# Second attention layer's quads: normalising behind the second mask, one tanh and gate a quad later, transposed tokens copied sooner

## The diff under test

It reorders three engines' programs and adds or removes no instruction.

- VectorE: in quads 2, 3, 4, 7 and 9 `l1_normalise` moves from before the first two masks to behind them. In quads 5 and 11 it stays where it was. The gate of the first tile's second half moves from quad 10 to quad 11, before the copies of that quad.
- ScalarE: the tanh that goes with it moves from quad 10 to quad 11. The copy of transposed reciprocals moves two exponentials later in quads 2 to 4. `own_xT_high(0)` in quad 7 moves ahead of one exponential.
- TensorE: the last quad's PV product moves ahead of the two pairs of gated transposes.

```diff
@@ TensorE
+            l1_pv(QUADS - 1)
             own_gated_transposes(0, 0)
             own_gated_transposes(0, 1)
-            l1_pv(QUADS - 1)
             l1_proj(1, range(CH))
@@ ScalarE, for n in range(QUADS)
-                if n in (9, 10):
-                    own_tanh(0, n - 9)
+                if n in (9, 11):
+                    own_tanh(0, n // 11)
                 if n + 1 < QUADS:
                     l1_exp(4 * n + 4)
-                if 0 < n < 5:
-                    l1_recipT(n - 1)
-                elif n in (6, 8, 10):
+                if n == 7:
+                    own_xT_high(0)
+                if n in (1, 6, 8, 10):
                     l1_recipT(out_of(n) - 1)
                 if n + 1 < QUADS:
                     l1_exp(4 * n + 5)
-                if n == 7:
-                    own_xT_high(0)
-                if n + 1 < QUADS:
                     l1_exp(4 * n + 6)
+                if 1 < n < 5:
+                    l1_recipT(n - 1)
@@ VectorE, for n in range(QUADS)
-                if 1 < n < 6:
-                    l1_normalise(n - 2)
-                elif n in (7, 9, 11):
+                if n in (5, 11):
                     l1_normalise(n // 2 + 1)
                 if n < 4 or n in (5, 7, 9):
                     l1_recip(out_of(n))
                 if n + 1 < QUADS:
                     l1_mask(4 * n + 4)
                     l1_mask(4 * n + 5)
+                if 1 < n < 5:
+                    l1_normalise(n - 2)
+                elif n in (7, 9):
+                    l1_normalise(n // 2 + 1)
                 if n < 4:
                     l1_pT(4 * n + 1)
+                if n == 11:
+                    own_gate(0, 1)
@@
-                if n > 8 and n < 11:
-                    own_gate(0, n - 9)
+                if n == 9:
+                    own_gate(0, 0)
```

## The program it belongs to

```python
# second attention: 32 heads of 16, causal, ALiBi
qkv = x @ w_attn + b_attn
scores = q @ k^T * (1 / 16) + slopes * (j - i)       # causal
out = softmax(scores) @ v
x = layernorm(x + out @ w_proj + b_proj)
# second FFN
x12 = x @ w12.T + b12
x1, x2 = split(x12)
x = layernorm(x + (silu(x1) * x2) @ w3.T + b3)
```

## Where the time went without the edit

| what | value |
|---|---|
| median of 3 runs | 514.65 us (514.23 to 515.54) |
| profiled execution, its own time | 513.59 us |
| its span, slowest core | 511.8 us (cores 509.0 to 511.8) |
| TensorE busy | 488.0 us, 95% |
| VectorE busy | 414.5 us, 81% |
| ScalarE busy | 296.6 us, 58% |
| chain that ended last | TensorE 76%, VectorE 10%, ScalarE 5%, issue 3% |
| TensorE busy from 430 to 440, 440 to 450, 470 to 480 us | 8.90, 9.03, 8.76 of 10 us |

### Its profile

One profiled execution on the slowest core, in us unless ns is written; L12 is line 12 of the kernel. 1 busy time (PEld: TensorE's weight loads), 2 busy tenths in 40 slices (PEclk: granted clock), 3 DMA queues, 4 the chain that ended last, 5 costly groups with the idle time before them and its releaser, 6 DMA issues.

```text
span 511.8 us, 9657 instructions; the slowest of 8 cores (509.0 to 511.8 us)
## 1 busy us (share of the span) xinstructions
PE 488.0 (95%) x3298; PEld 419.0 (82%) x3298; DVE 414.5 (81%) x879; ACT 296.6 (58%) x813; POOL 338.4 (66%) x502
## 2 busy tenths in 40 slices
PE   9899899999999999999999999999999999889893
PEld 8788788888888988888888888888998977666672
DVE  2769989979979988987987996868968688875775
ACT  3468667666766766657666766641312487777600
POOL 0669999998998983991970990798955867235110
PEclk9999999999999999999999999999999999999998
DMA  7345131323213221221220121124031322001001
GB/s 147 116 137 201 43 123 63 104 83 84 81 63 104 85 85 37 83 80 46 83 71 12 50 75 43 41 84 135 11 121 66 103 84 84 3 2 44 1 1 41
DMA packets 13009, 37.36 MB, mean 73 GB/s; under 512 B 1824, under 2 KB 2080, under 8 KB 12832
## 3 DMA queue, kind: packets, MB, share of 16 engines
q1 hardware_dynamic: 12960, 36.73, 22.7%
HBM read 36.20 MB, written 0.52 MB: 72 GB/s over the span
## 4 chain that ended last, share of the span: by engine, by line
PE 76%; DVE 10%; ACT 5%; issue 3%; DMA 2%; POOL 2%; SPq 1%; DVEq 0%; ACTq 0%; POOLq 0%
PE bank L573 22%; PE bank L575 21%; PE bank L574 21%; PE bank L944 2%; PE bank L739 2%; DMA stage<-in_w_kv 2%; ACT probs L1330 2%; PE bank L932 1%; PE bank L963 1%; DVE probs L1772 1%; PE bank L1024 1%; DVE work L1782 1%; POOL wq_l L440 1%; DVE pT_hl L1479 1%; PE bank L747 1%
## 5 line engine op out<-in xcount | busy, mean ns | idle before, releaser
L440 POOL TENSOR_TENSOR wo_l<-stage,wo_h 128x256 fp32r<-128x256 f32 x96 | 84.4, 880 | 7.7
L438 POOL CAST wq_h<-stage 128x256 fp32r<-128x256 f32 x92 | 48.6, 528 | 61.5 <-PE bank L575 51.3
L440 POOL TENSOR_TENSOR wq_l<-stage,wq_h 128x256 fp32r<-128x256 f32 x92 | 78.1, 849 | 7.4
L1148 ACT ACTIVATE work<-bank 64x512 f32<-64x512 f32 (+3 forms) x113 | 63.8, 569 | 23.8 <-PE bank L575 15.2
L573 PE MATMUL bank<-xT_h,wq_h 128*128 128x512 f32 (+1 forms) x200 | 72.2, 361 | 3.7 <-POOL wq_l L440 1.6
L575 PE MATMUL bank<-xT_h,wq_l 128*128 128x512 f32 (+1 forms) x200 | 70.5, 352 | 0.0
L574 PE MATMUL bank<-xT_l,wq_h 128*128 128x512 f32 (+1 forms) x200 | 70.3, 352 | 0.0
L573 PE MATMUL bank<-wo_h,aT_hl 128*128 128x512 f32 x152 | 60.8, 400 | 1.8 <-DVE aT_hl L1479 1.0
L438 POOL CAST wo_h<-stage 128x256 fp32r<-128x256 f32 x96 | 58.0, 605 | 2.8 <-PE bank L575 2.8
L575 PE MATMUL bank<-wo_h,aT_hl 128*128 128x512 f32 x152 | 59.4, 391 | 0.0
L574 PE MATMUL bank<-wo_l,aT_hl 128*128 128x512 f32 x152 | 59.4, 391 | 0.0
(11 more groups left out here) (168 smaller groups left out, 1426.8 us busy)
## 6 DMA issues: line engine op xcount, KB each, us to landing
stage<-in_w_o SPq DMA_DIRECT2D x16, 512.0 KB, 3.6
stage<-in_w_q SPq DMA_DIRECT2D x14, 512.0 KB, 3.6
stage<-in_w_kv SPq DMA_DIRECT2D x16, 256.0 KB, 2.6
stage<-in_w_down SPq DMA_DIRECT2D x4, 512.0 KB, 3.6
probs<-in_xT SPq DMA_DIRECT2D x4, 256.0 KB, 5.5
stage<-in_w_q SPq DMA_DIRECT2D x4, 256.0 KB, 8.7
xn<-in_x SPq DMA_DIRECT2D x1, 1024.0 KB, 7.6
stage<-in_w_up0a SPq DMA_DIRECT2D x2, 512.0 KB, 4.0
```

The costliest lines, as they stand in the source:

```text
L438: nc.gpsimd.tensor_copy(w_h[key][:, piece], raw).then_inc(s_high, 1)
L440: last = nc.gpsimd.tensor_tensor(w_l[key][:, piece], raw, word(w_h[key][:, piece]), ALU.subtract)
L1148: return nc.scalar.activation(dst, src, ACT.Copy)
```

## On the chip

The edit hardly moved the run time (+0.37%).

The changed kernel takes 516.2 us (515.16 to 520.28) where the kernel before, timed beside it, takes 514.43 us. The ratio is 1.0037, with a 95% interval of 1.0024 to 1.005: slower, by about 1.9 us (1.2 to 2.6 us). The profiled execution has a span of 513.7 us on its slowest core, 511.8 us before.

The account below looks back on a forecast made before the run. No engine is full; the last handover among VectorE, ScalarE and TensorE sets each second-layer quad's time. Terms -0.4 - 0.3 - 0.4 + 0.3 = -0.8 us from 514.65 gave about 513.8 us, range 512.4 to 515.2.

Parts of the forecast that it names:

- The step that failed: Quads 2 and 4: normalising behind the second mask no longer delays the first exponential, gaining 0.4 and 0.3 us.
- quad 3: Normalising moved behind the second mask on VectorE here too; counted as giving nothing.
- Quad 7: High copy of the first tile's transposed tokens stands behind one exponential instead of two, gaining about 0.4 us.
- The last quads: Later tanh and gate bring the last quad's transposes forward about 0.8 us, mostly given back; the tail loses 0.3 us.
- The mechanism named for that: Tail: gated subtractions before VectorE's last normalising make the last high copy and projection's last chunk about half a microsecond later.
- The way to the other side: Early gains in quads 2 to 7 absorbed by the next handover, tail costs a full microsecond: 515.6 us; no separate chance.

## Afterwards

### Why the prediction was wrong

The forecast was 513.8 us, range 512.4 to 515.2 us, with slower by over 0.3% given a chance of 0.11. Measured were 516.2 us, 0.37% slower than the kernel before beside it.

**The main cause.** In quads 2 to 4 the normalising moved from in front of VectorE's masks, where it cost nothing in quad 2 and delayed no exponential in quad 4, to between the second and the third mask, where ScalarE and TensorE then waited for the later masks. Quads 0 to 2 took 0.49 us longer and quads 3 and 4 together 1.07 us longer. With the normalising and ScalarE's copy of the reciprocals put back in these quads alone, both losses vanished to within 0.01 us and the kernel took as long as before (ratio 1.0, 0.9982 to 1.0018).

**The step that failed: that behind the second mask the normalising would no longer delay the first exponential, worth 0.4 us in quad 2 and 0.3 us in quad 4.** It hadn't delayed it. The prediction read the normalising on the chain of waits as time that would be saved.

- In quad 2 the next instruction on VectorE, the reciprocal, needs the sums of the quad's exponentials. These ended at 426.92 us; the reciprocal started at 426.95 us with the normalising in front, and waited 0.91 us without it. So the first mask and the first exponential came no sooner: ScalarE's idle time of 0.53 us, which was taken for the most that could be gained, is still 0.53 us. The third mask came later, and ScalarE waited 0.37 us for it. Moving the normalising and the copy in quad 2 alone cost 0.49 us.
- In quad 4 the first mask came 0.20 us sooner (6.55 us behind the start of quad 2's low key halves, 6.75 us before), but the first exponential followed ScalarE's own copies and started at 7.64 us, 7.63 us before. TensorE's next scores need the last mask, and its wait for that went from 0.66 to 1.12 us. Moving quad 4 alone cost 0.47 us.

The gain of 0.7 us that was expected of these quads was a loss of 1.56 us.

**What the prediction left out: quad 3 and GpSimd.** Quad 3 was given nothing. Its first exponential did come 0.21 us sooner (3.17 us behind the start of quad 2's low key halves, 3.38 us before), and still it cost 0.60 us by subtraction (1.07 less 0.47). A part of that is GpSimd's order: it makes the rows of reciprocals behind the copies of the previous output, which wait for the normalising. With the rows made first, 0.33 us of it came back. The remaining 0.27 us were not isolated by a run of their own; the trace of the changed kernel shows ScalarE waiting 0.61 us for the third mask there, where it had no wait before. ScalarE's later copy of the reciprocals, moved alone in quads 2 to 4, cost 0.04 us.

**Quad 7: right, and under-sized.** The copy of the transposed tokens one exponential sooner was put at 0.4 us. Counted from the quad's first exponential the copy starts at 0.60 us, 1.20 us before, and from the first projection to the first up product the kernel gained 0.56 us. That gain stayed when quads 2 to 4 were put back. The copy was not moved alone.

**The last quads: right in kind, too small.** TensorE's transposes for the last quad were expected 0.8 us sooner and most of that given back, with a net loss of 0.3 us. The wait before these transposes fell from 1.51 to 0.72 us, 0.79 us. All of it was given back before the second projection, which starts 0.04 us later, counted from the first up product. By the trace, 0.43 us went into the last PV product, which waits 0.99 us for the copy behind the gate, and 0.41 us into the gated transposes behind it; no run separates the two. The projection then took 0.56 us longer to its residual. The mechanism named for that, the last normalising behind the gated subtractions, holds: with it put first, this piece fell from 3.69 to 3.11 us. The tail's price was 0.6 us where 0.3 us were forecast.

In all, +1.56 us in quads 2 to 4, -0.56 us in quad 7 and +0.6 us in the tail make 1.6 us. The measured ratio gives 1.9 us with an interval of 1.2 to 2.6 us; nothing further is claimed about the 0.3 us between them.

The way to the other side that the prediction named, gains of the early quads absorbed and a tail that costs a full microsecond, was also not what happened: the early quads were no neutral ground but the loss itself.

### What to carry to other kernels

An instruction on the chain of waits saves its time only if what follows it has nothing else to wait for: before moving it, look up when the next instruction's other inputs are ready. In quad 2 the sums arrived 0.03 us before the next instruction started, which says that the slot was free. Ask also which instruction of a run the other engines wait for; in quads 2 and 3 ScalarE came to wait for the third mask and in quad 4 TensorE waited for the last, so 0.65 us put into the middle of the run hurt. And follow the moved result through every in-order queue that takes it up: work that does not use it, but stands behind a user of it, comes late too.

### What the runs showed of the hardware

The stages of a kernel of 514 us repeat within about 0.05 us from core to core and from run to run, apart from single values up to 0.09 us off. They do so even on a chip on which the kernel before took 4 us longer (518.38 against 514.54 us), and where the first stage starts up to 7 us apart on the cores of one run (408.35 and 415.41 us). That made effects of 0.3 to 0.6 us legible from single profiles (0.04 us is at the edge), where the interval of the total time, from 20 executions of each kernel, is 0.7 us to either side.
